# Batch 0's rows turned at steps 237 and 238 of attention, its weights at 251 and 253, and an inverse root by Newton's steps on VectorE

## The chip, the cores and the metric

The kernel runs on one core of a Trainium2 chip. The metric is the device time of one execution in microseconds (us); the median of several runs counts. TensorE's granted clock has two levels in the profiles here, 2.4 GHz (1.00) and 1.2 GHz (0.50).

## The reference

Two transformer layers with modulated layer norms on x of 4 batches × 1024 tokens × 128 features. What matters here is layer 0: attention with 16 heads of 8 features, and behind it a mixture of experts (16 small experts, 4 chosen per token in 2 of 4 groups, and a shared part).

```python
h = _layernorm(x) * (1 + ca) + sa
x = x + ga * _L0_attn_ref(h, ...)          # softmax(q k^T) v, 16 heads
h = _layernorm(x) * (1 + cb) + sb          # (x - mean) / sqrt(var + 1e-5)
x = x + gb * _L0_ffn_ref(h, ...)           # router: sigmoid, top groups, top 4
```

The second norm, the router's logits, the ranking of the experts and the combine weights of batch 0 are computed already during the end of attention, since batch 0's rows are final after a quarter of it. For the other batches this work is done beside the expert products of the batch before.

## The kernel before, in words

Attention is one list of 256 steps (`ALL_STEPS`), 16 for each of 16 units (4 batches × 4 groups of 4 heads). The steps are written out by hand on each engine in the same order, and joined by semaphores. In a step TensorE computes four score products, one for each head (`scores`, line 1146), then what `behind(k)` asks for (a turning of an output block, of row maxima, or a projection of the next batch), then `values(k - 2)` (line 1177): eight products of the probabilities with v. ScalarE makes four exponentials (line 813), each [128, 512], out of the scores' banks, and empties what TensorE turned (`take`; line 790 for an output block, 786 for row maxima; the copy of a finished block is line 777). VectorE finds the maxima of score rows for the unit ahead (line 520). POOL (GpSimd) adds finished blocks to x (lines 914 and 917) and splits weights into two parts (lines 944 and 121); SP stores the row maxima.

The order around the change is set by constants in steps (lines 535 to 577). A block of output ends every 8 steps; it is copied at step 8j+2 (`COPY`), turned at 8j+3 (`TURN`), its reciprocal is taken by VectorE at 8j+5 (`INVERT`) and POOL adds it at 8j+6 (`ADD`). The values of step 240, and of 248, wait for that copy (`a_oT`, line 1175), and stand in TensorE's order in steps 242 and 250. Row maxima are asked for until step 234 (`LAST_ROWS`). Up to step 239 the scores use three banks of PSUM (`SCORES`), and the maxima of rows four more. From step 240 (`ALONE`, the last unit) the scores have six banks, and bank 6 (`READY`) serves the work for batch 0.

That work is, with its place before:

- `ready_norm` (lines 300 to 327), VectorE: statistics of 8 tiles, variance plus epsilon (312), then it waits for ScalarE's square root (line 820, in step 234), takes the reciprocal (316) and one Newton step (317 to 320), and writes the eight normed tiles xn (326) in step 235 (`NORMED`). On ScalarE the root and the exponentials need different tables.
- `ROWS_TURNED`: TensorE turns xn in halves at steps 241 and 242 (line 1228), VectorE scales and shifts each half (702), and POOL splits it a step later (976, 121).
- `LOGITS`: TensorE's 16 router instructions stand at the end of step 243 (line 1233), ScalarE's exponential for the sigmoid in 244 (823), and VectorE then runs `ready_routes` (345 to 370), four parts of it at the end of each step from 245 on, until `combine` (369) is written.
- `WEIGHTS_TURNED`: TensorE turns the first half of combine at step 253 (line 1195) and the second behind the last output block, after step 255. VectorE's `ready_weights` (372 to 388) splits both into three bf16 parts (c_parts) after the last reciprocal.

A barrier of all engines (`S.end()`) then closes attention, and the expert stage begins (first product at line 115).

Of the kernel before, what the change touches and what calls it, by code (L numbers as in the profile page):

```python
# [19 lines left out]
U32 = mybir.dt.uint32  # L20
ALU = mybir.AluOpType
# [5 lines left out]
EPS = 1e-5  # L27
# [55 lines left out]
def adaln_program(nc, t, shape):  # L83
# [18 lines left out]
    with ExitStack() as ctx:  # L102
# [197 lines left out]
        def ready_norm(dve, ch, S, pre, b, done):  # L300

            tt, link = dve.tensor_tensor, ch.link
            for n in range(NT):
                ch.did(dve.bn_stats(stats[:, n, :], x_all[:, b * NT + n, :]))
                if n % 4 == 3:
                    yield
            ch.wait()
            for n in range(NT):
                ch.did(dve.bn_aggr(mv[:, n, :], stats[:, n, :]))
            ch.wait()  # L310
            step = [ln[:, i, :] for i in range(7)]
            dve.tensor_scalar(step[0], mv[:, :, 1], EPS, None, ALU.add).then_inc(S[pre + "var"], 1)
            yield
            yield
            dve.wait_ge(S[pre + "std"], done + 1)
            link(dve.reciprocal(step[2], step[1]))
            link(tt(step[3], step[2], step[2], ALU.mult))
            link(tt(step[4], step[3], step[0], ALU.mult))
            link(dve.tensor_scalar(step[5], step[4], -0.5, 1.5, ALU.mult, ALU.add))
            link(tt(step[6], step[5], step[2], ALU.mult))  # L320
            if done:
                dve.wait_ge(S[pre + "xT"], 2 * done)
            for n in range(NT):
                if n % 2 == 0:
                    yield
                dve.tensor_scalar(xn[:, n, :], x_all[:, b * NT + n, :], mv[:, n, 0:1], ln[:, 6, n:n + 1],
                                  ALU.subtract, ALU.mult).then_inc(S[pre + "xn"], 1)
# [68 lines left out]
        with ExitStack() as own:  # L396
# [7 lines left out]
                      "p_var", "p_std", "p_xn", "p_xT", "p_hT", "p_h_high", "p_h_low", "p_logits", "p_scores", "p_combine",  # L404
# [172 lines left out]
            NORMED, ROWS_TURNED, LOGITS, WEIGHTS_TURNED = LAST_ROWS + 1, (ALONE + 1, ALONE + 2), ALONE + 4, ALONE + 13  # L577
            assert UNITS % BUFFERS == 1 and LAST_ROWS < ALONE
# [16 lines left out]
            with nc.Block() as block:  # L595
                @block.vector
                def _(dve):
# [84 lines left out]
                    for k in range(ALL_STEPS):  # L682
# [6 lines left out]
                        if k == LAST_ROWS:  # L689

                            dve.wait_ge(S["a_v_ops"], UNITS)
                            dve.wait_ge(S["a_scores"], bank_use((UNITS - 2) * STEPS, 0) + 1)
                            dve.wait_ge(S["a_added"], 2 * GROUPS)
                            normed = ready_norm(dve, ready_chain, S, "p_", 0, 0)
                            for _ in range(3):
                                next(normed)
                        if k == NORMED:
                            all_of(normed)
# [14 lines left out]
                    all_of(routed)  # L713
                    invert(2 * UNITS - 1, LAST_OUT)
                    dve.wait_ge(S["p_zero"], 1)
                    all_of(ready_weights(dve, ready_chain, S, "p_", 0, c_parts0, READY))

                @block.scalar
                def _(act):
# [87 lines left out]
                    for k in range(ALL_STEPS):  # L807
# [10 lines left out]
                        if k == LAST_ROWS:  # L818
                            act.wait_ge(S["p_var"], 1)
                            act.activation(ln[:, 1, :], ln[:, 0, :], ACT.Sqrt).then_inc(S["p_std"], 1)  # L820
# [244 lines left out]
                def _(pe):  # L1065
# [132 lines left out]
                    for k in range(ALL_STEPS):  # L1198
# [23 lines left out]
                        for c in range(2):  # L1222
                            if k == ROWS_TURNED[c]:
                                if c:
                                    pe.wait_ge(S["p_hT"], 1)
# [10 lines left out]
                        if k == WEIGHTS_TURNED:  # L1236
                            turn_weights(0)
# [3 lines left out]
                    turn_weights(1)  # L1241
# [915 lines left out]
```

## Time and profile before

| | us |
|---|---|
| median of 3 runs (lowest, highest) | 1687.29 (1686.37, 1687.84) |
| profiled execution, its time | 1684.23 |
| its span, first to last instruction | 1682.3 |
| TensorE busy | 1353.3 (80%) |
| VectorE busy | 1280.4 (76%) |
| ScalarE busy | 952.7 (57%) |
| GpSimd (POOL) busy | 605.0 (36%) |
| mean granted clock | 0.902 |

Times in the rows are from the start of the span. Attention's steps lie before 827 us, the expert stage behind it. A row of a timeline may merge several instructions (x4). The number in brackets is the idle time of that engine ahead of the row and what ended it. Busy shares are means over stages with different limits, so what the last steps of attention cost has to be read from those steps.

### The profile page before, as it was taken

Reading aid. Unit: us, or ns where it says so; the run is one execution under the profiler, and the core shown is the slowest. Engines: PE = TensorE matmul, PEld = TensorE weight load, DVE = VectorE, ACT = ScalarE, POOL = GpSimd, SP = SyncE. Lnnn points to the kernel's source line nnn. Section 1 sums busy time; section 2 is a strip of 40 time slices with the busy share of each in tenths; the row PEclk is TensorE's granted clock in tenths of the full one; section 3 lists DMA queues with packets and bytes.
Section 4 is the critical chain, followed back from the end, with each engine's and each line's share of the span. In section 5 each row is a group of like instructions: output and inputs, shape, how many; then the busy total and the mean of one; then the engine's idle time right before and its main releaser. Section 6 shows DMA issues by size and latency. Waiting matters only on the chain. (4 is left out here: it accounts for less than half of the span.)

```text
span 1682.3 us, 21472 instructions
## 1 busy us (share of the span) xinstructions
PE 1353.3 (80%) x7398; PEld 759.8 (45%) x7398; DVE 1280.4 (76%) x2052; ACT 952.7 (57%) x1776; POOL 605.0 (36%) x630
## 2 busy tenths in 40 slices
PE   5798889888888888888799999999997656108980
PEld 4022222222222222212388888888996555106760
DVE  5887888788878888893679889788655687716974
ACT  2157888788777888887465555654554111204652
POOL 4432002400231003333156556555654011472562
PEclk8569999999999999999799999999998777558995
DMA  3110211021112111000000000000000300014115
GB/s 112 49 37 29 75 45 39 14 82 47 47 47 83 59 59 59 20 2 1 1 1 1 1 0 1 1 1 1 1 1 1 104 15 14 32 53 127 42 42 154
DMA packets 65711, 63.02 MB, mean 37 GB/s; under 512 B 8578, under 2 KB 57186, under 8 KB 65218
## 3 DMA queue, kind: packets, MB, share of 16 engines
q1 hardware_dynamic: 60177, 51.74, 10.4%
q0 software_dynamic: 4096, 8.92, 1.5%
q8 instruction: 59, 0.97, 0.2%
q10 hardware_dynamic: 1329, 0.98, 0.2%
q14 instruction: 50, 0.41, 0.1%
HBM read 35.01 MB, written 26.21 MB: 36 GB/s over the span
## 5 line engine op out<-in xcount | busy, mean ns | idle before, releaser
L520 DVE TENSOR_REDUCE row_max<-psum 128x1 f32<-128x1024 f32 x512 | 603.2, 1219 | 108.7 <-PE psum L513 97.3
L813 ACT ACTIVATE prob<-psum 128x512 f32<-128x512 f32 x1024 | 532.7, 609 | 155.8 <-PE psum L1146 155.4
L513 PE MATMUL psum<-k_ops,q_ops 48*128 48x512 bf16 x1024 | 350.7, 405 | 12.6 <-DVE row_max L520 9.8
L1146 PE MATMUL psum<-q_ops,k_ops 51*128 51x512 bf16 x1024 | 306.8, 390 | 52.3 <-ACT prob L813 36.5
L121 POOL TENSOR_TENSOR act_low<-acts,act_high 128x512 fp32r<-128x512 f32 (+1 forms) x200 | 261.1, 1306 | 194.7 <-ACT act_high L1417 194.4
L1177 PE MATMUL psum<-prob,v_ops 128*32 128x512 f32 x2048 | 277.0, 614 | 22.3 <-ACT oT L777 22.3
L1146 PEld LDWEIGHTS psum<-q_ops,k_ops 51*128 51x128 bf16 x1024 | 74.7, 94 | 376.2 <-ACT prob L813 272.3
L1411 ACT ACTIVATE gated<-psum 128x512 f32<-128x512 f32 (+1 forms) x200 | 119.5, 597 | 161.0 <-PE psum L117 159.2
L1487 DVE TENSOR_TENSOR prod<-gated,psum 128x512 f32<-128x512 f32 x176 | 120.8, 686 | 78.2 <-PE psum L117 50.0
L1417 ACT ACTIVATE act_high<-acts 128x512 fp32r<-128x512 f32 (+1 forms) x200 | 124.9, 625 | 37.5 <-DVE acts L1490 34.6
L1490 DVE TENSOR_TENSOR acts<-prod,psum 128x512 f32<-128x512 f32 x176 | 120.9, 687 | 6.1
L513 PEld LDWEIGHTS psum<-k_ops,q_ops 48*128 48x128 bf16 x1024 | 74.6, 95 | 103.5 <-DVE row_max L520 91.1
L115 PE MATMUL psum<-h_parts,gate_high 128*128 128x512 f32 (+1 forms) x200 | 86.6, 433 | 4.9 <-PEq L46 4.9
L903 POOL CAST neg_part<-neg 32x128 bf16<-32x128 f32 x16 | 4.5, 280 | 234.9 <-issue 156.1
L115 PE MATMUL psum<-h_parts,up_high 128*128 128x512 f32 (+1 forms) x200 | 83.5, 418 | 6.4 <-DVE acts L1490 6.4
L2042 POOL DMA_INDIRECT choice_outs<-slot_out,targets x64 | 62.8, 982 | 69.0 <-ACT slot_out L1986 53.8
L1626 POOL DMA_INDIRECT slots<-h_now,to_slot_now x32 | 31.5, 985 | 142.1 <-DVE to_slot_now L1618 133.6
L117 PE MATMUL psum<-h_parts,gate_low 128*128 128x512 f32 (+1 forms) x200 | 81.6, 408 | 0.0
L116 PE MATMUL psum<-h_parts,up_high 128*128 128x512 f32 (+1 forms) x200 | 81.5, 407 | 0.0
L1177 PEld LDWEIGHTS psum<-prob,v_ops 128*32 128x32 f32 x2048 | 41.6, 108 | 88.0 <-ACT prob L813 47.6
L116 PE MATMUL psum<-h_parts,gate_high 128*128 128x512 f32 (+1 forms) x200 | 81.2, 406 | 0.0
L115 PE MATMUL psum<-act_high,down_high 128*128 128x512 f32 (+1 forms) x200 | 80.1, 400 | 0.8 <-POOL act_low L121 0.8
(350 smaller groups left out, 2277.8 us busy)
## 6 DMA issues: line engine op xcount, KB each, us to landing
slots<-zeros SPq DMA_DIRECT2D x8, 576.0 KB, 5.0
slots_raw<-slots SPq DMA_DIRECT2D x8, 576.0 KB, 7.2
choice_outs<-zeros SPq DMA_DIRECT2D x8, 512.0 KB, 7.2
expert_raw<-in_w_dram SPq DMA_DIRECT2D x16, 256.0 KB, 5.6
got<-choice_outs SPq DMA_DIRECT2D x8, 512.0 KB, 7.2
k_ops<-k_parts SPq DMA_DIRECT2D x31, 96.0 KB
q_ops<-q_parts SPq DMA_DIRECT2D x31, 96.0 KB
q_parts<-partq SPq DMA_DIRECT2D x18, 128.0 KB
```

The costliest lines, as they stand in the source:

```text
L115: pe.matmul(out, lh, rh, start=start, stop=False)
L116: pe.matmul(out, lh, rl, start=False, stop=False)
L121: return eng.tensor_tensor(low, full, high.bitcast(F32), ALU.subtract)
L513: last = pe.matmul(wide_bank(m)[:, c, :], q_ops[u % BUFFERS][rows, p, n * P:(n + 1) * P], k_ops[u % BUFFERS][rows, p, c * BANK:(c + 1) * B ...
L520: dve.tensor_reduce(rows[:, column(i):column(i) + 1], wide_bank(m).rearrange("p a n -> p (a n)"), axis=AX, op=ALU.max).then_inc(S["a_freed ...
L813: act.activation(prob[k % PROBS][:, h, :], ps[:, score_bank(use), :], ACT.Exp).then_inc(S["a_exp"], 1)
L1146: pe.matmul(ps[:, score_bank(use), :], k_ops[u % BUFFERS][rows, p, n * P:(n + 1) * P], q_ops[u % BUFFERS][rows, p, c * BANK:(c + 1) * BANK ...
L1177: last = pe.matmul(ps[h * QUAD:(h + 1) * QUAD, OUT, :], v_ops[u % 2][:, s % NT, h, :], prob[k % PROBS][:, h, :], start=(s % NT == 0), stop ...
L1411: act.activation(gated[i % 2][0:m, :], ps[0:m, i % 2, :], ACT.Silu).then_inc(S["f_silu"], 1)
L1417: act.activation(act_high[(i - 1) % RING][0:m, :], acts[(i - 1) % 2][0:m, :], ACT.Copy) \
L1487: tt(prod[i % 2][:], gated[i % 2][:], ps[:, 2 + i % 2, :], ALU.mult).then_inc(S["f_prod"], 1)
L1490: tt(acts[i % 2][:], prod[i % 2][:], weights_bank(i), ALU.mult).then_inc(S["f_act"], 1)
```

## The change

It gives `ready_norm` a second form (`alone=True`) that starts from an integer estimate of the inverse root and makes four Newton steps on VectorE, all in step 234; ScalarE's square root in attention's end is gone, and with it its semaphores. The other batches keep the old form. Rows are turned at steps 237 and 238, so the first of them waits until the row maxima have left the banks; router products go to the end of step 239, the exponential for them to 240; the ranking runs from step 241; the halves of combine are turned at 251 and 253, and VectorE's split of them starts at 251, ahead of the last reciprocal.

```diff
--- before.py
+++ after.py
@@ -297,7 +297,9 @@
         c_mid = ready("c_mid", [E0, T], BF16)
         c_parts0 = ready("c_parts0", [3 * 32, T], BF16)
 
-        def ready_norm(dve, ch, S, pre, b, done):
+        def ready_norm(dve, ch, S, pre, b, done, alone=False):
+
+
 
             tt, link = dve.tensor_tensor, ch.link
             for n in range(NT):
@@ -309,15 +311,27 @@
                 ch.did(dve.bn_aggr(mv[:, n, :], stats[:, n, :]))
             ch.wait()
             step = [ln[:, i, :] for i in range(7)]
-            dve.tensor_scalar(step[0], mv[:, :, 1], EPS, None, ALU.add).then_inc(S[pre + "var"], 1)
-            yield
-            yield
-            dve.wait_ge(S[pre + "std"], done + 1)
-            link(dve.reciprocal(step[2], step[1]))
-            link(tt(step[3], step[2], step[2], ALU.mult))
-            link(tt(step[4], step[3], step[0], ALU.mult))
-            link(dve.tensor_scalar(step[5], step[4], -0.5, 1.5, ALU.mult, ALU.add))
-            link(tt(step[6], step[5], step[2], ALU.mult))
+
+            def newton(inverse, out):
+                link(tt(step[3], inverse, inverse, ALU.mult))
+                link(tt(step[4], step[3], step[0], ALU.mult))
+                link(dve.tensor_scalar(step[5], step[4], -0.5, 1.5, ALU.mult, ALU.add))
+                link(tt(out, step[5], inverse, ALU.mult))
+
+            if alone:
+                link(dve.tensor_scalar(step[0], mv[:, :, 1], EPS, None, ALU.add))
+                link(dve.tensor_scalar(step[1].bitcast(U32), step[0].bitcast(U32), 1, None, ALU.logical_shift_right))
+                link(dve.tensor_scalar(step[2].bitcast(U32), step[1].bitcast(U32), -1.0, float(0x5F3759DF), ALU.mult, ALU.add))
+                for _ in range(3):
+                    newton(step[2], step[2])
+                newton(step[2], step[6])
+            else:
+                dve.tensor_scalar(step[0], mv[:, :, 1], EPS, None, ALU.add).then_inc(S[pre + "var"], 1)
+                yield
+                yield
+                dve.wait_ge(S[pre + "std"], done + 1)
+                link(dve.reciprocal(step[2], step[1]))
+                newton(step[2], step[6])
             if done:
                 dve.wait_ge(S[pre + "xT"], 2 * done)
             for n in range(NT):
@@ -401,7 +415,7 @@
                       "a_load0", "a_load1", "a_load2", "a_scores", "a_exp", "a_filled", "a_freed",
                       "a_neg", "a_negrows", "a_pv", "a_oT", "a_added", "a_dve", "a_ones", "a_zeros", "a_other",
                       "a_stored0", "a_recip", "a_raw", "a_w_high", "a_w_low",
-                      "p_var", "p_std", "p_xn", "p_xT", "p_hT", "p_h_high", "p_h_low", "p_logits", "p_scores", "p_combine",
+                      "p_xn", "p_xT", "p_hT", "p_h_high", "p_h_low", "p_logits", "p_scores", "p_combine",
                       "p_cT", "p_c_rest", "p_c_parts", "p_zero", "p_dve",
                       "a_l1", "a_l1_dve", "a_l1_act", "a_l1_pe", "a_l1_kept", "a_rows")
             OPS = PAIR * T * 2
@@ -574,8 +588,8 @@
 
             READY = OUT - 1
             LAST_ROWS = max(k for k in range(ALL_STEPS) if asked_for(k))
-            NORMED, ROWS_TURNED, LOGITS, WEIGHTS_TURNED = LAST_ROWS + 1, (ALONE + 1, ALONE + 2), ALONE + 4, ALONE + 13
-            assert UNITS % BUFFERS == 1 and LAST_ROWS < ALONE
+            ROWS_TURNED, LOGITS, WEIGHTS_TURNED = (LAST_ROWS + 3, LAST_ROWS + 4), LAST_ROWS + 6, (ALONE + 11, ALONE + 13)
+            assert UNITS % BUFFERS == 1 and LOGITS < ALONE + STEPS // 2
 
             def score_bank(use):
                 return use % SCORES if use < FIRST_USE[ALONE] else (use - FIRST_USE[ALONE]) % ALONE_BANKS
@@ -691,11 +705,7 @@
                             dve.wait_ge(S["a_v_ops"], UNITS)
                             dve.wait_ge(S["a_scores"], bank_use((UNITS - 2) * STEPS, 0) + 1)
                             dve.wait_ge(S["a_added"], 2 * GROUPS)
-                            normed = ready_norm(dve, ready_chain, S, "p_", 0, 0)
-                            for _ in range(3):
-                                next(normed)
-                        if k == NORMED:
-                            all_of(normed)
+                            all_of(ready_norm(dve, ready_chain, S, "p_", 0, 0, True))
                         for c in range(2):
                             if k == ROWS_TURNED[c]:
                                 dve.wait_ge(S["p_xT"], c + 1)
@@ -710,10 +720,14 @@
                         if k > LOGITS:
                             for _ in range(4):
                                 next(routed, None)
-                    all_of(routed)
+                        if k == WEIGHTS_TURNED[0]:
+                            all_of(routed)
+                            dve.wait_ge(S["p_zero"], 1)
+                            weights = ready_weights(dve, ready_chain, S, "p_", 0, c_parts0, READY)
+                        if k >= WEIGHTS_TURNED[0]:
+                            next(weights, None)
+                    all_of(weights)
                     invert(2 * UNITS - 1, LAST_OUT)
-                    dve.wait_ge(S["p_zero"], 1)
-                    all_of(ready_weights(dve, ready_chain, S, "p_", 0, c_parts0, READY))
 
                 @block.scalar
                 def _(act):
@@ -815,9 +829,6 @@
                                 copy_out(block_at(k, COPY))
                         if behind(k):
                             take(bank_use(k, GH), *behind(k))
-                        if k == LAST_ROWS:
-                            act.wait_ge(S["p_var"], 1)
-                            act.activation(ln[:, 1, :], ln[:, 0, :], ACT.Sqrt).then_inc(S["p_std"], 1)
                         if k == LOGITS:
                             act.wait_ge(S["p_logits"], 1)
                             act.activation(scores[:].rearrange("p n e -> p (n e)"), ps[:, READY, 0:NT * E0], ACT.Exp, scale=-1.0) \
@@ -1221,7 +1232,9 @@
                             values(k - 2)
                         for c in range(2):
                             if k == ROWS_TURNED[c]:
-                                if c:
+                                if c == 0:
+                                    pe.wait_ge(S["a_freed"], ROWS * UNITS)
+                                else:
                                     pe.wait_ge(S["p_hT"], 1)
                                 pe.wait_ge(S["p_xn"], 4 * (c + 1))
                                 for n in range(4):
@@ -1233,12 +1246,11 @@
                                 last = pe.matmul(ps[:, READY, n * E0:(n + 1) * E0], hT[:, n * P:(n + 1) * P], router[:],
                                                  start=True, stop=True)
                             last.then_inc(S["p_logits"], 1)
-                        if k == WEIGHTS_TURNED:
-                            turn_weights(0)
+                        if k in WEIGHTS_TURNED:
+                            turn_weights(WEIGHTS_TURNED.index(k))
                     values(ALL_STEPS - 2)
                     values(ALL_STEPS - 1)
                     turn_out(LAST_OUT, 2 * UNITS - 1)
-                    turn_weights(1)
             S.end()
```

## Rows read from the trace of the kernel before

**Rows 1.** Timeline, ScalarE, 753 to 773 us: start, length, line, operation, [idle before].

```profile
753.51 1.28 ACT L820 ACT_TABLE_LOAD   x1
...
756.18 1.28 ACT L813 ACT_TABLE_LOAD   x1
757.47 2.06 ACT L813 ACTIVATE prob<-psum 128x512 f32<-128x512 f32 x4
...
762.26 2.06 ACT L813 ACTIVATE prob<-psum 128x512 f32<-128x512 f32 x4 [2.14 <-PE psum L1146]
...
765.17 2.06 ACT L813 ACTIVATE prob<-psum 128x512 f32<-128x512 f32 x4 [0.73 <-PE psum L1146]
...
770.07 2.06 ACT L813 ACTIVATE prob<-psum 128x512 f32<-128x512 f32 x4 [0.39 <-PE psum L1146]
772.75 2.56 ACT L813 ACTIVATE prob<-psum 128x512 f32<-128x512 f32 x5 [0.61 <-PE psum L1146]
```

**Rows 2.** The same for 777 to 820 us.

```profile
777.53 0.71 ACT L777 ACTIVATE oT<-psum 128x512 f32<-128x512 f32 x1
...
781.39 2.06 ACT L813 ACTIVATE prob<-psum 128x512 f32<-128x512 f32 x4 [2.17 <-PE psum L1146]
...
785.99 2.06 ACT L813 ACTIVATE prob<-psum 128x512 f32<-128x512 f32 x4 [2.36 <-PE psum L1146]
...
798.56 0.94 ACT L777 ACTIVATE oT<-psum 128x512 f32<-128x512 f32 x1
...
802.21 2.06 ACT L813 ACTIVATE prob<-psum 128x512 f32<-128x512 f32 x4 [1.73 <-PE psum L1146]
...
804.76 4.03 ACT L813 ACTIVATE prob<-psum 128x512 f32<-128x512 f32 x8 [0.30 <-PE psum L1146]
812.22 2.06 ACT L813 ACTIVATE prob<-psum 128x512 f32<-128x512 f32 x4 [3.43 <-PE psum L1146]
...
818.79 0.60 ACT L777 ACTIVATE oT<-psum 128x512 f32<-128x512 f32 x1 [1.68 <-PE psum L1177]
```

**Rows 3.** Timeline, TensorE, 753 to 812 us.

```profile
753.66 0.60 PE L1146 MATMUL psum<-q_ops,k_ops 51*128 51x512 bf16 x3
...
775.36 0.66 PE L1228 MATMUL psum<-ident,xn 128*128 128x128 f32 x4
...
783.62 1.96 PE L1233 MATMUL psum<-router,hT 128*128 128x16 f32 x16
...
799.64 1.93 PE L1177 MATMUL psum<-prob,v_ops 128*32 128x512 f32 x8 [2.15 <-ACT oT L777]
801.51 1.04 PE L1146 MATMUL psum<-q_ops,k_ops 51*128 51x512 bf16 x4
...
810.56 1.02 PE L1195 MATMUL psum<-ident,combine 128*16 128x128 f32 x4 [3.15 <-DVE combine L369]
```

**Rows 4.** Timeline, VectorE, 755 to 827 us.

```profile
755.75 0.17 DVE L312 TENSOR_SCALAR ln<-mv 128x8 f32<-128x8 f32 x1
...
757.24 2.14 DVE L326 TENSOR_SCALAR xn<-x_all,mv,ln 128x128 f32<-128x128 f32 x8
...
788.26 0.23 DVE L707 TENSOR_SCALAR scores<-scores 128x128 f32<-128x128 f32 x1 [6.66 <-ACT scores L823]
...
791.77 1.37 DVE L340 TENSOR_TENSOR tied<-group_score 128x128 f32<-128x128 f32 x1
...
810.22 0.29 DVE L369 TENSOR_TENSOR combine<-masked,inverse 128x128 f32<-128x128 f32 x1
...
825.66 0.68 DVE L383 TENSOR_TENSOR c_parts<-c_rest,c_mid 16x512 bf16<-16x512 f32 x1
```

**Rows 5.** Timeline, POOL, 821 us.

```profile
821.34 0.45 POOL L917 TENSOR_TENSOR x_all<-x_all,head_out 128x128 f32<-128x128 f32 x1
```

**Rows 6.** Stretches: us; busy PE, PEld, DVE, ACT, POOL; granted clock, DMA, GB/s.

```profile
757.00:762.00 5.00, 3.88 (x16) 1.15 (x16) 2.56 (x11) 2.82 (x6) 0.00 (x0) 0.50 0.00 0
...
827.00:836.00 9.00, 8.49 (x24) 6.97 (x25) 4.55 (x13) 4.41 (x7) 2.51 (x3) 0.63 0.01 2
```

## The prediction

> **What bounds the kernel now.** All that the change touches happens in the last 22 of attention's 256 steps and in the barrier behind them, so I read the timelines of that stretch engine by engine, and each time asked who waits. ScalarE first, because it carries the step: four exponentials take 2.06 us, and while they run back to back nothing else counts. The reader is to see where they don't. After step 234 a table load, the root, and a second table load stand between two steps: the exponentials of 234 end at 753.51 and those of 235 start at 757.47, and step 236 starts only at 762.26, although steps 237 and 238 need 2.45 us each (765.17 to 770.07 [rows 1]). In the last unit there are four more holes: before steps 243 and 244, before 254, and before the last copy [rows 2]. TensorE's timeline names their causes: the turning of the second rows and 16 small router products stand in its order before the scores of 243 and 244, and at step 253 it waits 3.15 us for combine [rows 3]. VectorE shows the chain behind that: scores arrive at 788.26, combine is done by 810.5, and the pieces of the weights end at 826.34, which is the last thing before the barrier; POOL's last add has ended at 821.79 [rows 4, 5]. Last the clock: behind each long wait TensorE runs at 1.2 GHz for some microseconds (granted 0.50 behind the root, 0.63 where the next stage opens [rows 6]), and its eight values then take 1.9 us, where a step has room for 1.0 to stay at 2.45 [rows 3].
>
> **The change part by part.** Gains are positive; I follow the start of ScalarE's exponentials.
>
> Root removed, steps 235 and 236. The scores of 235 were in work at 753.66, its first three 0.6 long [rows 3], so its exponentials could start about 0.5 us later, at 754.15. A step lasts 2.45; with four transpositions of the block (0.6, as the four at 775.36) and 0.2 for their bank, the step 236 starts at 757.4 instead of 762.26: 4.85. This takes in that TensorE, which no longer waits some 4 us there (753.66 to step 235's first exponential at 757.47), keeps 2.4 GHz; the old spell at 0.50 lay right behind that wait [rows 6]. ScalarE: Activation LUTs, section What ACT_TABLE_LOAD costs, in the Trainium skill, has some 1.28 us of load and 1.38 of drain at each switch; the rows show 1.28, but the exponential directly behind the second load. By its figure, an estimate, the two switches would give 5.3 us, and this term 1.4 more.
>
> Newton's steps on VectorE, 234. Three preparing operations and sixteen linked ones, instead of six with a wait. One linked small operation costs 0.2: from L312 at 755.75 to the first xn at 757.24 there are six of them and a wait of 0.3. From 755.75 on, 19 of them end at 759.65, against 757.24 before; the first four xn at 760.7, all eight at 761.8 [rows 4]. The shift and the multiply on U32 are in no row; I bound them by 0 and by 1.37, the slowest row on up to 128 elements [rows 4], and take 0.2, as the other operations on 8 elements need; at the upper end the xn come 2.3 later and TensorE waits 0.7. TensorE comes to the first rows at about 762.3 (237 starts at 757.4 + 2.9, values end 2.0 later), so 1.6 us of slack: cost 0. Behind them in VectorE's order stands the reciprocal of block 28, for a POOL addition two steps later that nobody awaits.
>
> Rows and logits moved to 237 to 240. These steps run on three score banks, so TensorE paces them and all that is put into its order is paid: 0.6 and 0.6 for the turnings, 1.9 for the router products (1.96 with the overlap at 783.62 [rows 3]), less 0.2 that step 239 took over its 2.45 anyway (770.07 to 772.75) [rows 1]: −2.9. Step 240 then starts at 770.8 instead of 772.75. VectorE's shift of each half (0.8) fits into the two microseconds between the turnings; POOL's two splits of h run at 238 and 239, where it has only small work. The wait for a_freed at 237 was met at 753.5. The logits' exponential only changes its place: 0. SP's storing of the row maxima is not passed by anything on its queue.
>
> Steps 242 to 244 relieved. The stall of 242 stays, as TensorE needs the copy that ScalarE makes halfway through that step. Step 250 shows it without rows to turn: from the copy at 798.56 to the next step 3.65, and 2.55 to the one after. Before, it was 3.86 and 4.60 (777.53, 781.39, 785.99 [rows 2]). The difference is 2.25.
>
> Weights' first turning at 251. VectorE's chain from scores to combine took 22.2 us [rows 4]. It now starts at about 773.1 and ends at 795.4. TensorE reaches the turning near 799.8, slack 4.4: the wait is gone, the transposition costs 0.6 before step 252: −0.6. POOL lengthens the chain: one operation took 1.37 beside a POOL subtraction, where an operation of its size takes 0.3, as at 810.22 [rows 4]. POOL's last two weight splits now stand behind the addition of step 246, which waits for VectorE's reciprocal at 245; the two before them run ahead. So about the same number of meetings.
>
> Steps 252 to 255. Before, from 804.76 to the end of the last exponential at 817.11 (818.79 less 1.68), 12.35 [rows 2]; without the wait and its spell at 1.2 GHz, sixteen exponentials back to back make 8.05: 4.3. The second turning is hidden, as it lies 0.2 us inside the exponentials. The last copy comes 1.1 instead of 1.7 after them: 0.5.
>
> The tail. The weights' pieces are done at steps 251 to 255, so the barrier waits for POOL (821.79) and not for VectorE (826.34) [rows 4, 5]: 4.55. The last reciprocal now queues behind the weights' pieces, but ScalarE's take comes some 4 us after them: 0. What is late next is POOL's chain of copy, turning, reciprocal and two additions.
>
> Sum: 4.85 − 2.9 + 2.25 − 0.6 + 4.3 + 0.5 + 4.55 = 12.95, say 12.9 us. The profiled execution took 1684.23 and would take 1671.3; the median of the runs lies 3.06 above it, so 1687.29 − 12.9 = 1674.4. Behind the barrier nothing changes but the moment.
>
> **The rivals.** (1) A kinder clock. The spell behind step 242 doesn't come, because the stretch before it was denser (1.5 us: values 0.9 and scores 0.4 shorter, and 0.2 in the step behind), and the next stage, which opened at 0.63 [rows 6], opens at 2.4 GHz, as TensorE now idles only some 3 us before it (3.0: 0.63 over 9 us is 6.7 us at the lower level, some 6 of them in work, and half of that comes back). Gain 17.4: 1669.9. Against it: waits of 2.15 and 3.15 us were each followed by low clock [rows 3]. TensorE: Matmul & The Clock Gate, What's actually happening, in the Trainium skill, says the throttled state is the default and activity lifts it, which allows either. (2) VectorE's chains are late: the Newton steps or the ranks stretched beside POOL. If each of POOL's ten operations beside the ranks (four splits of two, one addition of two) cost 1.1, it is 11 less the slack of 4.4 at 251, 6.6: 1681.0. For it: the 1.37 row; against it: the slacks of 1.6 and 4.4. (3) The tail gives nothing, since the last reciprocal or the barrier holds it up by as much: gain 8.4, 1678.9. Against it: POOL and TensorE had long been idle. (4) The moves cancel: rows in TensorE-paced steps cost all that the last unit gets back, and only small parts stay: 1687. It needs some 10 us of loss in steps 237 to 239, three times what their rows give. (5) Slower: the clock falls at 237 to 239, where TensorE does many small operations, and stays at 1.2 GHz to the end of attention. There a step costs about 1.9 (values) + 1.0 (scores) [rows 3], 2.9, against 1.97 now, 0.93 more in each of 16 steps, and 1.1 more in each of the 5 before: 20.4, and so 1694.8. It decides from 14 such steps on; against it: each low spell ended after about 3 to 6 us [rows 3, 6]. (6) That the change does not do what it says can be left to (4).
>
> **How the numbers follow.** Forecast 0.62, with its own range 1671.5 to 1677; rival (1) 0.15, (2) 0.10, (3) 0.07, (4) 0.03, (5) 0.03. The range reaches down to (1) and up past (3) and the milder half of (2): 1669.8 to 1679.2. A measurement of this kernel can tell some 0.2%, 3.4 us, from no change. Faster takes the forecast and rivals (1) to (3), 0.94; same 0.03; slower 0.03.
>
> **What would show it.** No table load between 753 and 758, and step 236 some 4.8 us after the end of 234's exponentials plus a little; step 240 2 us earlier than now, 244 some 4.2, the end of the last exponential near 809; no wait of TensorE for combine; POOL's last add, not a piece of the weights, right before the barrier, and the first product of the next stage near 814.5. I am wrong if TensorE waits for xn at 237 or for combine at 251, if the steps 237 to 239 take over 4 us more than 7.6, or if the next stage is slower than its like now.

## The result, and the profile after

| | before | after |
|---|---|---|
| median of 5 runs each, us | 1687.84 | 1666.72 (1665.16 to 1670.59) |
| ratio, 95% interval | | 0.9881 [0.9868, 0.9895] |
| span of the profiled execution, us | 1682.3 | 1663.3 |
| mean granted clock | 0.902 | 0.909 |

The change saves 21.1 us, where 12.9 were forecast; 1666.72 lies below the lower end of the range, 1669.8. A second set of runs gave 16.9 us less, 1670.38 (below), which lies inside the range: the size itself moves from set to set. Two executions further on that took nearly twice the time (3040.53 us of the kernel before, 3128.65 of root_only) are left out of the ratios.

ScalarE's timeline of the changed kernel answers to [rows 1, 2] (start, length, line, operation, [idle before]; L827 is an exponential, L791 the copy of a block, L1423 the next stage):

```profile
752.93 2.07 ACT L827 ACTIVATE prob<-psum 128x512 f32<-128x512 f32 x4 [0.65 <-PE psum L1157]
...
756.20 2.07 ACT L827 ACTIVATE prob<-psum 128x512 f32<-128x512 f32 x4 [1.02 <-PE psum L1157]
...
769.52 2.06 ACT L827 ACTIVATE prob<-psum 128x512 f32<-128x512 f32 x4 [2.27 <-PE psum L1157]
...
774.47 0.72 ACT L791 ACTIVATE oT<-psum 128x512 f32<-128x512 f32 x1
...
776.81 2.06 ACT L827 ACTIVATE prob<-psum 128x512 f32<-128x512 f32 x4 [0.65 <-PE psum L1157]
...
778.93 12.87 ACT L827 ACTIVATE prob<-psum 128x512 f32<-128x512 f32 x26
791.37 0.92 ACT L791 ACTIVATE oT<-psum 128x512 f32<-128x512 f32 x1
...
793.91 2.07 ACT L827 ACTIVATE prob<-psum 128x512 f32<-128x512 f32 x4 [0.65 <-PE psum L1157]
...
796.58 7.95 ACT L827 ACTIVATE prob<-psum 128x512 f32<-128x512 f32 x16 [0.41 <-PE psum L1157]
805.71 0.60 ACT L791 ACTIVATE oT<-psum 128x512 f32<-128x512 f32 x1 [1.19 <-PE psum L1188]
...
810.07 1.28 ACT L1423 ACT_TABLE_LOAD   x1 [2.73 <-PEq L46]
```

There is no table load up to 810. Step 235 starts at 752.93 and 236 at 756.20; 240 at 769.52. Of the four holes in the last unit two are gone (before 244 and 254, inside the runs of x26 and x16), and 0.65 is left before 243 and 1.19 before the last copy; behind the copy of step 250 it is 0.65 and 0.41 before 251 and 252.

TensorE, for [rows 3]. The turnings of the rows stand at 761.07 and later, the router products at 767.15; the waits for a block's copy are 2.15 us long as before, but the eight values behind them take 1.06 and not 1.93; the two turnings of combine at 795.55 and 799.16 wait for nothing:

```profile
761.07 0.66 PE L1241 MATMUL psum<-ident,xn 128*128 128x128 f32 x4
...
767.15 1.96 PE L1246 MATMUL psum<-router,hT 128*128 128x16 f32 x16
...
775.33 1.06 PE L1188 MATMUL psum<-prob,v_ops 128*32 128x512 f32 x8 [2.15 <-ACT oT L791]
...
792.43 1.06 PE L1188 MATMUL psum<-prob,v_ops 128*32 128x512 f32 x8 [2.15 <-ACT oT L791]
...
795.55 0.60 PE L1206 MATMUL psum<-ident,combine 128*16 128x128 f32 x4
...
799.16 0.60 PE L1206 MATMUL psum<-ident,combine 128*16 128x128 f32 x4
```

VectorE and then POOL, for [rows 4, 5]. The two integer operations (L323 is the shift) cost 0.17 as their neighbours, the Newton chain ends at 758.39, combine is done at 794.5, the last piece of the weights at 802.7, and POOL's last addition at 808.76 is what the barrier waits for:

```profile
754.54 0.17 DVE L322 TENSOR_SCALAR ln<-mv 128x8 f32<-128x8 f32 x1
754.74 0.17 DVE L323 TENSOR_SCALAR ln<-ln 128x8 uint32<-128x8 uint32 x1
...
758.39 2.78 DVE L340 TENSOR_SCALAR xn<-x_all,mv,ln 128x128 f32<-128x128 f32 x8
...
771.79 0.65 DVE L717 TENSOR_SCALAR scores<-scores 128x128 f32<-128x128 f32 x1 [6.17 <-ACT scores L834]
...
794.24 0.29 DVE L383 TENSOR_TENSOR combine<-masked,inverse 128x128 f32<-128x128 f32 x1
...
802.06 0.68 DVE L397 TENSOR_TENSOR c_parts<-c_rest,c_mid 16x512 bf16<-16x512 f32 x1
```

```profile
808.31 0.45 POOL L928 TENSOR_TENSOR x_all<-x_all,head_out 128x128 f32<-128x128 f32 x1
```

The clock, for [rows 6] (us; busy PE, PEld, DVE, ACT, POOL; granted clock, DMA, GB/s): full from 754 to 808, low again where the next stage opens.

```profile
754.00:778.00 24.00, 19.29 (x137) 6.60 (x137) 14.07 (x54) 17.39 (x38) 10.62 (x15) 1.00 0.01 2
778.00:808.00 30.00, 25.27 (x184) 6.18 (x176) 21.88 (x39) 26.35 (x55) 6.43 (x9) 1.00 0.00 1
808.00:816.00 8.00, 5.90 (x15) 4.60 (x16) 2.27 (x7) 3.00 (x4) 1.63 (x3) 0.57 0.01 2
```

In the tables below **the stretch** is the time from the end of VectorE's last row maximum (step 234) to the first table load of the next stage: 753.5 to 827.5 before, 74.0 us, and 752.3 to 810.1 after, 57.8 us. Of the 19.0 us between the two spans 16.2 are there. The rest lies where nothing was changed: 1.2 us ahead of it, −3.7 in the expert stage (from there to the first table load behind 1150 us), +5.4 behind that. In these two parts TensorE runs the same 1936 and 978 products in both kernels, but is busy for 455.7 and then 459.4 us in the expert stage (granted clock 0.99 and 0.98), and for 197.6 and then 192.3 behind it (0.72 and 0.73): what differs there is again the time at the low clock.

### The profile page after: what moved, and what is told of

The parts are those of the page before. It is cut to its first block and busy times, and to the rows that moved or that the text cites. A ratio compares the mean times of both kernels' runs of the same rounds, so it can differ in the third digit from the quotient of the medians.

```text
span 1663.3 us, 21482 instructions
## 1 busy us (share of the span) xinstructions
PE 1342.5 (81%) x7398; PEld 755.3 (45%) x7398; DVE 1288.2 (77%) x2065; ACT 949.3 (57%) x1773; POOL 607.9 (37%) x630
## 5 line engine op out<-in xcount | busy, mean ns | idle before, releaser
L827 ACT ACTIVATE prob<-psum 128x512 f32<-128x512 f32 x1024 | 532.5, 609 | 148.6 <-PE psum L1157 148.2
L1188 PE MATMUL psum<-prob,v_ops 128*32 128x512 f32 x2048 | 273.5, 606 | 23.3 <-ACT oT L791 22.6
L1423 ACT ACTIVATE gated<-psum 128x512 f32<-128x512 f32 (+1 forms) x200 | 119.6, 598 | 171.7 <-PE psum L117 170.2
```

The source lines that it names most:

```text
L827: act.activation(prob[k % PROBS][:, h, :], ps[:, score_bank(use), :], ACT.Exp).then_inc(S["a_exp"], 1)
L1188: last = pe.matmul(ps[h * QUAD:(h + 1) * QUAD, OUT, :], v_ops[u % 2][:, s % NT, h, :], prob[k % PROBS][:, h, :], start=(s % NT == 0), stop ...
L1423: act.activation(gated[i % 2][0:m, :], ps[0:m, i % 2, :], ACT.Silu).then_inc(S["f_silu"], 1)
```

## The experiments

The kernels were measured in three sets, each with its own runs of the kernel before: before_again, after_again, root_only and moves_only (median of before 1687.28); weights_late, rows_late, newton_twice and filled (1688.45); before_filled, filled_steps and filled_newton_all (1687.80). Each ratio is against its own set. The interval is that of the ratio; "clock" is the mean granted clock over the stretch of the profiled execution.

| kernel | median, us | ratio [95%] | stretch, us | clock |
|---|---|---|---|---|
| before, first profile | 1687.84 | | 74.0 | 0.83 |
| before_again | 1687.39 | 1.0001 [0.9986, 1.0017] | 73.9 | 0.86 |
| before_third (one run) | 1686.60 | | 77.5 | 0.76 |
| before_filled | 1677.49 | 0.9952 [0.9937, 0.9968] | 70.5 | 0.94 |
| after, first profile | 1666.72 | 0.9881 [0.9868, 0.9895] | 57.8 | 0.99 |
| after_again | 1670.38 | 0.9913 [0.9888, 0.9939] | 62.1 | 0.91 |
| root_only | 1678.21 | 0.9957 [0.9941, 0.9973] | 67.1 | 0.88 |
| moves_only | 1677.29 | 0.9952 [0.9934, 0.9970] | 69.1 | 0.82 |
| weights_late | 1673.71 | 0.9920 [0.9894, 0.9947] | 65.3 | 0.89 |
| rows_late | 1672.91 | 0.9914 [0.9889, 0.9939] | 67.5 | 0.89 |
| newton_twice | 1673.30 | 0.9913 [0.9887, 0.9938] | 67.4 | 0.84 |
| filled | 1664.52 | 0.9869 [0.9847, 0.9891] | 57.6 | 1.00 |
| filled_steps | 1666.47 | 0.9888 [0.9861, 0.9916] | 58.5 | 0.97 |
| filled_newton_all | 1682.61 | 0.9985 [0.9968, 1.0002] | 58.6 | 0.97 |

The question was the same for most of them: is the gain the schedule's, as the prediction added it up, or the clock's? Theory A is the prediction's reading (a wait of some 2 us is followed by a short spell at 1.2 GHz, always in the same places); theory B is that whether a spell follows, and how long it lasts, changes from execution to execution. A spell is a stretch of some microseconds at 1.2 GHz.

**before_again and after_again**: the two kernels unchanged.

> The kernel before, unchanged: how much its own time and the places of the low clock spells move. Theory A (the spells follow the waits, as the prediction assumed): the same four spells in attention's end, behind the root, behind the waits for the block's copy at steps 242 and 250, and behind the wait for combine; from the end of step 234's exponentials to the first product of the next stage 74.0 us again. Theory B (a wait of about 2 us at 242 or 250 may or may not be followed by a spell, whatever the kernel): at least one of these spells is missing or moved, and that stretch differs from 74.0 by 1 to 3 us. Both: median within 0.1% of the kernel before.

> The changed kernel, unchanged: theory A (the changed schedule itself keeps the clock up at 242 and 250): from the end of step 234's exponentials to the first product of the next stage 57.8 us again and no spell before the barrier. Theory B (it depends on the moment): a spell at 242 or 250 in this profile, and 59 to 61 us. Both: ratio 0.9865 to 0.990; under B the runs spread over some 5 us.

The kernel before ran from 1679.1 to 1690.0 over 36 runs. Its second profile has the same four spells and a stretch of 73.9, as theory A said of it; only the one behind the root is shorter (granted 0.50 from 759.0 to 762.4). The changed kernel's second profile is another one than its first. ScalarE's timeline, and TensorE's values behind the second wait:

```profile
775.67 0.73 ACT L791 ACTIVATE oT<-psum 128x512 f32<-128x512 f32 x1
...
778.27 2.06 ACT L827 ACTIVATE prob<-psum 128x512 f32<-128x512 f32 x4 [0.90 <-PE psum L1157]
...
781.67 12.85 ACT L827 ACTIVATE prob<-psum 128x512 f32<-128x512 f32 x26 [1.15 <-PE psum L1157]
794.08 0.93 ACT L791 ACTIVATE oT<-psum 128x512 f32<-128x512 f32 x1
...
802.11 7.95 ACT L827 ACTIVATE prob<-psum 128x512 f32<-128x512 f32 x16 [2.15 <-PE psum L1157]
```

```profile
795.14 1.93 PE L1188 MATMUL psum<-prob,v_ops 128*32 128x512 f32 x8 [2.15 <-ACT oT L791]
```

From the copy at 775.67 to step 244 at 781.67 it is 6.0 us, and from the copy at 794.08 to step 252 at 802.11 it is 8.0; in the first profile 4.5 and 5.2. The waits of TensorE ahead are 2.15 us each in both. So theory B holds for the changed kernel: the spells at 242 and 250, which the prediction had assumed, came here and had not come in the first profile. They are worth 4.3 us. The stretch of 62.1 is above the 59 to 61 expected, the runs spread over 10.2 us and not 5, and the ratio, 0.9913, is above the expected 0.9865 to 0.990.

**root_only**: Newton's form and no root on ScalarE, rows and weights where they were.

```diff
-normed = ready_norm(dve, ready_chain, S, "p_", 0, 0)
+all_of(ready_norm(dve, ready_chain, S, "p_", 0, 0, True))
-act.activation(ln[:, 1, :], ln[:, 0, :], ACT.Sqrt).then_inc(S["p_std"], 1)
```

> The kernel before with the Newton form in step 234 and no root on ScalarE, all turnings where they were. By the prediction's first term alone: step 236 starts 4.85 us earlier, everything behind it keeps its shape, 4.9 us less, ratio 0.9971. Rival (the removed stall is given back at the next fixed wait, in step 240 or at combine): under 2 us, ratio above 0.9988. Rival (the rest of the unforeseen gain is the root's): 8 us or more, ratio under 0.9953.

9.1 us less by the medians, 0.9957 by the ratio, which is 7.3 us. The interval, 4.6 to 10.0 us, holds the forecast 4.9 near its end and also the rival's 8, so the time alone decides between neither. The profile does for the steps themselves; ScalarE:

```profile
756.54 2.06 ACT L823 ACTIVATE prob<-psum 128x512 f32<-128x512 f32 x4 [1.02 <-PE psum L1153]
...
767.02 5.00 ACT L823 ACTIVATE prob<-psum 128x512 f32<-128x512 f32 x10 [0.61 <-PE psum L1153]
```

From the end of 234's exponentials (752.63) to step 240 it is 14.4 us, against 19.25 in [rows 1]: 4.86, the forecast. The stretch is 6.9 shorter than 74.0; the other 2.0 lie behind step 250, where the spells and the wait for combine fell differently.

**moves_only**: the changed kernel with the root back.

```diff
-all_of(ready_norm(dve, ready_chain, S, "p_", 0, 0, True))
+all_of(ready_norm(dve, ready_chain, S, "p_", 0, 0))
+if k == LAST_ROWS:
+    act.wait_ge(S["p_var"], 1)
+    act.activation(ln[:, 1, :], ln[:, 0, :], ACT.Sqrt).then_inc(S["p_std"], 1)
```

> The changed kernel with ScalarE's root and its two table loads back in step 234. By the prediction's other terms (-2.9 + 2.25 - 0.6 + 4.3 + 0.5 + 4.55): 8.1 us less than before, ratio 0.9952. If the spells at 242 and 250 stay away as in the changed kernel, about 3 more: 0.9934. If the two parts are not additive because TensorE, after the root's wait, turns the rows at the lower clock, the gain is under 7.

The ratio is the forecast one, 8.1 us. In the profile, though, the stretch is only 4.9 shorter than 74.0: behind the root's wait TensorE stays at 1.2 GHz through the turning of the rows,

```profile
757.00:771.00 14.00, 12.26 (x45) 2.81 (x45) 3.04 (x11) 7.13 (x16) 2.21 (x6) 0.52 0.01 2
```

where the first profile of before was back at full clock at 762 us. The two parts sum to 7.3 + 8.1 = 15.4 us by ratios, the whole is 14.7 [10.3, 18.9] in the same set; they add up as far as so wide an interval can tell.

**weights_late**: combine turned at 253 and at the end, split behind the last reciprocal.

```diff
-WEIGHTS_TURNED = (ALONE + 11, ALONE + 13)
+WEIGHTS_TURNED = (ALONE + 13,)
...
     turn_out(LAST_OUT, 2 * UNITS - 1)
+    turn_weights(1)
```

> The changed kernel with the halves of combine turned at step 253 and after the last block, and split by VectorE after the last reciprocal, as before. By the prediction: no wait for combine at 253, but the tail is back: the stretch is 4.55 - 0.6 = 4 us longer than the changed kernel's of the same spells, 61.8 us without a spell before the barrier, up to 66 with three; VectorE's split is the last thing before the barrier; ratio 0.9935. Rival (something else holds the barrier): under 1 us longer.

The stretch is 65.3, inside the expected 61.8 to 66, with a spell behind the wait of step 250 and a short one behind the router products (values of 1.93 us at 768.84, with no long wait ahead of them). VectorE's split is again last: it ends at 815.3 where POOL is done at 810.7, 4.55 us earlier. That is the term of 4.55.

```profile
814.61 0.68 DVE L397 TENSOR_TENSOR c_parts<-c_rest,c_mid 16x512 bf16<-16x512 f32 x1
```

**rows_late**: rows turned at 241 and 242, logits at 244, weights early.

```diff
-ROWS_TURNED, LOGITS = (LAST_ROWS + 3, LAST_ROWS + 4), LAST_ROWS + 6
+ROWS_TURNED, LOGITS = (ALONE + 1, ALONE + 2), ALONE + 4
```

> The changed kernel with the rows turned at 241 and 242 and the logits at 244, as before, the weights at 251 and 253. By the prediction VectorE's chain of 22 us then ends about 6 us after TensorE has come to the turning at 251: a wait of 5 to 7 us there, all of the steps 252 to 255 behind it; stretch 66.5 us, ratio 0.9955, so nearly 9 us of the gain need the earlier rows. Rival (TensorE-paced steps 237 to 239 cost what the last unit gives back, and only the early weights count): within 2 us of the changed kernel.

The stretch is 67.5 (66.5 expected), and the wait at 251 is there:

```profile
804.51 1.02 PE L1206 MATMUL psum<-ident,combine 128*16 128x128 f32 x4 [5.10 <-DVE combine L383]
```

So in this profile the early weights need the earlier rows. The time does not bear out the size: a ratio of 0.9955 was expected and 0.9914 [0.9889, 0.9939] came, no worse than the 0.9913 of after_again; the median is 2.5 us above after_again's and 6.2 above the changed kernel's first, not the 9 of the expectation. What the earlier rows are worth in the usual run stays open.

**newton_twice**: eight Newton steps in place of four.

```diff
-for _ in range(3):
+for _ in range(7):
     newton(step[2], step[2])
```

> The changed kernel with eight Newton steps instead of four, so 16 more linked operations of 0.2 us on VectorE, 3.2 us. TensorE turns the first rows some 1.3 us after the fourth xn in the changed kernel's trace; so it waits about 1.9 us at step 237, and all behind it shifts by that: stretch 1.9 us longer at equal spells. If VectorE's work in 234 were free whatever its length: 0. If POOL's split of the row maxima, slowed beside it, delayed step 240: more than 3.2.

TensorE waits 1.96 us for xn, as worked out, but that is not the price:

```profile
764.67 0.63 PE L1241 MATMUL psum<-ident,xn 128*128 128x128 f32 x4 [1.96 <-DVE xn L340]
...
768.76 1.12 PE L1241 MATMUL psum<-ident,xn 128*128 128x128 f32 x4
...
773.56 3.60 PE L1246 MATMUL psum<-router,hT 128*128 128x16 f32 x16
```

All behind it runs at 1.2 GHz from 765.6 to 782.7: the second turning takes 1.12, the router products 3.60 in place of 1.96. The stretch is 67.4, 5.3 us more than the changed kernel's second profile and 9.6 more than its first. In this execution the slack of the Newton chain, 1.3 us, was thus worth far more than its length. But the profiled run was the slowest of the four (1677.00); their median, 1673.30, is 2.9 above after_again's, and the ratios of the two are both 0.9913, so for the usual run no such price is shown.

**filled**: FILL is 2, so two idle products in each of three waits of TensorE; nobody reads what they compute.

```diff
+if k in (ALONE, ALONE + NT):
+    pe.wait_ge(S["p_scores"], 1)
+    for _ in range(FILL):
+        pe.matmul(ps[:, READY, :], ident[:], hT[:, 0:BANK], start=True, stop=True)
...
     turn_out(LAST_OUT, 2 * UNITS - 1)
+    pe.wait_ge(S["p_c_parts"], 1)
+    for _ in range(FILL):
+        pe.matmul(ps[:, READY, :], ident[:], hT[:, 0:BANK], start=True, stop=True)
```

> The changed kernel with two idle products of TensorE (the unit matrix times h, 128x512, written to a free bank and read by nobody) in each of three waits: ahead of the values of step 240 and of 248, where TensorE waits 2.15 us for the block's copy, and behind the last turning, ahead of the barrier. Theory B (the spells at 242 and 250 are these waits, met or not by luck of the moment): none before the barrier, 57.8 to 58.5 us from the end of step 234's exponentials to the next stage's first product, and this stage opens at 2.4 GHz, which gives 2.6 us more behind it; ratio 0.984 to 0.988 and a smaller spread than the changed kernel's. Theory A (the clock there doesn't hang on these waits): spells as before, ratio about 0.991. Rival (the idle products last longer than the wait): every stretch 1 to 3 us longer, no gain.

This is the fastest kernel of the study, 2.2 us under the changed kernel's first median and 5.9 under its second, though its interval overlaps both of theirs; four of five runs lie within 1.4 us. TensorE:

```profile
788.82 1.98 PE L1189 MATMUL psum<-hT,ident 128*128 128x512 f32 x4
790.96 1.07 PE L1193 MATMUL psum<-prob,v_ops 128*32 128x512 f32 x8
...
805.37 1.88 PE L1261 MATMUL psum<-hT,ident 128*128 128x512 f32 x4
808.63 0.60 PE L115 MATMUL psum<-h_parts,gate_high 128*128 128x512 f32 x1 [1.38 <-PEq L46]
```

The products (L1189) take 1.98 of the 2.15 us and delay nothing: the values start at 790.96, 0.16 behind them. The next stage opens at 808.63 with a product of 0.60 and full clock, where it was 0.79 with a granted clock of 0.63 in the kernel before and 0.57 in the changed one. TensorE: Matmul & The Clock Gate, What's actually happening, in the Trainium skill, calls the throttled state the default and says that activity lifts it; this run agrees, with the clock held at 1.00 over the whole stretch. One such profile shows little, as the changed kernel's first had no spell up to 808 either; the count shows more. Without idle products, five of ten waits at steps 242 and 250 were followed by a spell (after, after_again, moves_only, weights_late, newton_twice); with them none of six (filled, filled_steps, filled_newton_all).

**filled_steps**: without the idle products ahead of the barrier.

> The changed kernel with the idle products in the two waits of steps 242 and 250 only, none ahead of the barrier. Stretch from the end of step 234's exponentials to the next stage's first product 57.6 us as with all three, no spell in it before the barrier; the next stage opens at 1.2 GHz again and loses some 2.6 us there; so the median lies about 2.6 us above the fully filled kernel's (1664.5), some 1667. Rival (the unfilled wait ahead of the barrier costs nothing, and the fill there neither): the same median within 0.5.

Median 1.95 us above filled (2.6 expected), though the intervals of the two ratios overlap. A short spell at 770.4, behind the router products, cost 0.9 us of stretch in this profile. Here TensorE had waited no longer than 0.53 us just before, so not every spell stands behind a long wait; moves_only, weights_late and filled_newton_all have one at the same place, and its cause stays open.

**before_filled**: the kernel before with idle products in its four long waits.

```diff
+FILL = {LAST_ROWS + 1: 4, ALONE + 2: 2, ALONE + 10: 2, WEIGHTS_TURNED: 3}
```

> The kernel before with idle products of TensorE in its four long waits: 4 in the root's (step 235), 2 each in those of steps 242 and 250, 3 in that for combine (253). If the low clock behind these waits is what made the steps there long, apart from the waits themselves: no spell up to the last block, the stretch falls from 74.0 to about 68.5 us, ratio 0.997. Then the schedule alone is worth 68.5 - 57.6 = 11 us, and the rest of the change's 16.2 in its first profile is clock. Rival (spells hide in the waits): the stretch stays over 72.

The fills take 3.70 us behind the first scores of 235 and 2.84 at the wait for combine (L1192). The spells are gone up to that wait, and the kernel is 8.1 us faster by the ratio, where 0.997, 5 us, was expected, without any change of its schedule. The stretch fell only to 70.5 (68.5 expected), which is 3.5 less than in the first profile of before: with the steps shorter, TensorE comes earlier to the turning and waits for VectorE's chain again, 1.96 us behind the fills.

```profile
752.79 3.70 PE L1192 MATMUL psum<-hT,ident 128*128 128x512 f32 x8
...
801.81 2.84 PE L1192 MATMUL psum<-hT,ident 128*128 128x512 f32 x6
806.61 0.61 PE L1208 MATMUL psum<-ident,combine 128*16 128x128 f32 x4 [1.96 <-DVE combine L369]
```

Between before_filled and filled, both nearly free of spells (one of 3.4 us is left behind the turning at 806.61), the change gives 70.5 − 57.6 = 12.9 us of stretch.

**filled_newton_all**: filled, and Newton's form for batches 1 to 3 in the expert stage.

```diff
-normed = ready_norm(dve, ch, S, "f_", b + 1, b)
+normed = ready_norm(dve, ch, S, "f_", b + 1, b, True)
-if at == NORM_AT:
-    deviation(b + 1)
```

> The fully filled kernel with the Newton form for batches 1 to 3 too, in the expert stage, so that six table loads of ScalarE are gone. The trace shows TensorE waiting only some 0.4 us behind each root there, while VectorE is over 80% busy and would run 19 linked operations in one piece, 3.9 us instead of 1.2: expected 1 to 3 us lost at each of the three norms, median 3 to 9 us above the fully filled kernel's. Rival (the table loads bound this stage, 2.8 us each time): 3 to 8 us less.

18 us slower than filled, where 3 to 9 were expected; the expert stage takes 485.9 us in place of 472.4. VectorE's chain runs in one piece. In the first of the three norms its shift alone takes 1.27 beside a POOL operation (0.17 in the others), and TensorE stands 4.35 us, then 3.27 in each of the other two, and runs at 1.2 GHz for some microseconds behind them (0.63 a product, 0.41 otherwise). VectorE first, then TensorE:

```profile
819.71 1.27 DVE L323 TENSOR_SCALAR ln<-ln 128x8 uint32<-128x8 uint32 x1
```

```profile
825.92 0.82 PE L115 MATMUL psum<-h_parts,up_high 128*128 128x512 f32 x1 [4.35 <-DVE acts L1508]
```

**before_third**: one more profile of the kernel before.

> One more look at the kernel before. Most of its runs take 1687 to 1689 us at a mean granted clock of 0.897; the two profiles so far are of rarer runs (1684.2 at 0.902, 1681.0 at 0.907). If this one is of the usual kind: theory B says that the 4 to 7 us over the earlier profiles lie in the stages behind attention's end, which the change does not touch, as longer time at the low clock there (over 217 us behind the expert stage, 384.7 us long or more), and the stretch of attention's end is 74 us once more. Rival (the usual runs are longer in attention's end, so that the change gains more there than the profiles show): the stretch is 77 us or more and the rest about 380.

My theory placed the missing microseconds behind the stretch, and fell; the rival holds for the stretch, which is 77.5. Behind the expert stage it is 382.7 us, between what the two expected. ScalarE:

```profile
754.74 2.06 ACT L813 ACTIVATE prob<-psum 128x512 f32<-128x512 f32 x4
...
759.56 2.06 ACT L813 ACTIVATE prob<-psum 128x512 f32<-128x512 f32 x4 [2.17 <-PE psum L1146]
...
763.66 2.06 ACT L813 ACTIVATE prob<-psum 128x512 f32<-128x512 f32 x4 [1.92 <-PE psum L1146]
767.41 2.06 ACT L813 ACTIVATE prob<-psum 128x512 f32<-128x512 f32 x4 [1.69 <-PE psum L1146]
771.17 2.06 ACT L813 ACTIVATE prob<-psum 128x512 f32<-128x512 f32 x4 [1.69 <-PE psum L1146]
774.92 2.06 ACT L813 ACTIVATE prob<-psum 128x512 f32<-128x512 f32 x4 [1.69 <-PE psum L1146]
```

The first exponentials behind the root start at 754.74; then a step takes 4.8, 4.1, 3.75, 3.76 and 3.75 us, where the first profile had 2.45 from step 237 on [rows 1]. The windows show why:

```profile
754.00:778.00 24.00, 21.32 (x78) 3.30 (x78) 2.80 (x12) 13.78 (x28) 4.97 (x9) 0.50 0.01 2
778.00:801.00 23.00, 19.53 (x138) 6.56 (x136) 11.93 (x25) 19.75 (x43) 9.23 (x12) 1.00 0.00 0
```

24 us at 1.2 GHz, from the root's wait to step 241, and then none behind step 242, where the first profile had one; that gives back 1.4 of the 4.9 us that step 240 comes later, and leaves 3.5. Of before's 36 runs in the first set 25 had a mean clock of 0.897 or 0.898 and took 1686.5 to 1690.0, as this one; the other 11, at 0.900 to 0.907, took 1679.1 to 1685.6, and the profile that the prediction was read from, at 0.902 and 1684.23, was like those.

## Why the prediction was wrong

The step that failed is the pricing of the low clock: the prediction took each spell's place and length from one execution, kept those at 242 and 250 in the changed kernel, and carried the sum to the median, 3.06 us above the profiled execution, as if that distance stayed.

**The root's term** was right as read: 4.85 forecast, 4.83 measured (8.75 from 234's end to 236 before, 3.92 after), and 4.86 in root_only up to step 240. It was wrong as a price for the median: it took the low spell behind the root, 6.8 us long in the profile before, from one execution. In before_third it lasts 24, and each step in it takes 3.75 us in place of 2.45; why it lasts so much longer behind the same wait of 3.86 us stays open. From the end of 234's exponentials to step 240 it is 24.2 us there and 19.2 in [rows 1], 4.9 us more, of which 3.5 are left at the end of the stretch.

**Rows and logits at 237 to 240**: −2.9 forecast; step 240 starts 2.0 us earlier in relation to 234's end, 1.95 by the two terms. Right.

**Steps 242 to 244**: 2.25 forecast with a spell behind 242. Without one (first profile) 4.0, with one (second) 2.5.

**Step 250 and the turning at 251**: −0.6 forecast, the spell behind 250 left in the sum. From the copy to step 252 it was 6.2, and is 5.2 in the first profile and 8.0 in the second: +1.0 and −1.8. The prediction had put this uncertainty at 1.5 us in its rival 1 and only for step 242; it is 4.3 us for both.

**VectorE's chain** took 22.7 us (22.2). Its slack at 251 was 1.0 us in the first profile, not 4.4, since TensorE came earlier; nobody waited.

**Steps 252 to 255 and the copy**: 4.4 and 0.5 (4.3 and 0.5). **The tail**: 4.3 (4.55), with POOL last as forecast.

The stretch of the first pair gives 16.2: the 12.95 of the sum and 3.3 of spells that did not come. The second pair, with the spells, gives 11.8, a little under the sum. So 1666.72 lies below the range in part by the luck of its five runs. Against before_third's stretch the first profile after gives 19.7, which leaves 1.4 of the median's 21.1 outside the stretch, where the time at the low clock differs too. That the usual run of the kernel before has the long spell is argued from this one profile and from the times: for nine of the ten kernels changed only in the stretch, the gain by the ratio is nearer to 77.5 less their stretch than to 74.0 less it (before_filled 8.1, against 7.0 and 3.5); root_only is the exception (7.3, against 10.4 and 6.9).

Of the rivals, the kinder clock (1) came by half: none of the forecast spells in the first profile, both in the second, and the next stage opened low in both. The late chains (2), the held tail (3) and the cancelling moves (4) did not happen: TensorE waited for neither xn nor combine, the tail gave 4.3, and moves_only gains 8.1. The clock that stays low (5) was a real mechanism with the wrong kernel: the kernel before does it behind its root in before_third, and newton_twice in its profile. The Trainium skill's page ScalarE: Activation LUTs, What ACT_TABLE_LOAD costs, would by an estimate have made the root's term 1.4 larger by a drain; the exponentials behind the second load start at once in each profile of before, so the larger gain is not that.

## What to carry to other kernels

The price of a wait of TensorE is not its length: in steps that wait little for anything but TensorE, a wait of 2 to 4 us went with 3, 7, 14, 17 or 24 us at half the clock, another each time. So read more than one profile before pricing a stall, compare the profiled execution's clock with that of the usual runs, and look for work to put into the wait; in before_filled idle products were enough. An inverse root by Newton's steps paid here where VectorE was idle and had slack, and cost much more than the table loads (18 us for three norms) where VectorE was the busy engine.

## What the runs showed of the hardware

The same wait of 2.15 us, at the same place of the same kernel, was followed by values of 1.06 us in one execution and of 1.93 in another (step 250 of the changed kernel). Four products of 128x512 in f32, as 8 passes, filled 3.70 us ahead of step 235's last scores in before_filled, and its profile has no spell behind the root, where all three of the kernel before have one, of 6.8, 3.4 and 24 us. A shift on U32 of 128x8 cost 0.17 us, like the f32 operations of that size next to it, and once 1.27, beside a POOL operation of 1.29. Four profiles of the changed order (moves_only, weights_late, filled_steps, filled_newton_all) have a spell of 3.4 to 6.8 us that begins at the router products, with no wait over 0.53 us just ahead of it.
